# Routed attention heads: the weighted values of all 512 queries in one group of matmuls, read by one pass of each engine

## Chip, core and metric

The kernel runs on one core of one Trainium2 chip. The metric is the device time of one execution in microseconds, compared by the median of several runs.

## The reference

Four layers follow each other on x of 8 batch entries, 512 positions and 256 features: an attention with 16 heads, a product with ternary weights, an attention with a window and grouped keys, and a layer of routed heads. After each comes x + layer(x), normalised. The change touches the last one alone, which the reference computes so (H = 8 heads, E = 8 experts, P = 128):

```
q = jnp.einsum('bsd,hpd->bhsp', x, q_w.reshape(H, P, D))
k = jnp.einsum('bsd,hpd->bhsp', x, k_w.reshape(H, P, D))
xv = jnp.einsum('bsd,hedp->bshep', x, v_w.reshape(H, E, D, P))
v = jnp.einsum('bshep,bshe->bhsp', xv, gate_v)
att = jax.nn.softmax(jnp.einsum('bhqp,bhkp->bhqk', q, k) * SCALE, axis=-1)
ctx = jnp.einsum('bhqk,bhkp->bqhp', att, v)
weighted = ctx[:, :, :, None, :] * gate_o[..., None]
out = jnp.einsum('bshep,hepd->bsd', weighted, o_w.reshape(H, E, P, D))
```

## The kernel before

`first_layers` computes the first three layers and the gates, `routed_heads` the last layer, `last_norm` the final normalisation. `routed_heads` has one program per engine, written out by hand; engines meet by semaphores alone. `heads` (L1307) builds the loop: over pairs of heads (`Fori` over 4), and in it for each of the two heads (`parity`) one copy of the pass for batch entry 0 and a loop over entries 1 to 7 with a second copy. So each engine's code holds four copies of the pass, and 64 passes run. After them `last_outputs` does the outputs of the last pass.

Each product of single-precision numbers is made of three matmuls: every operand is split into a high half, a rounded copy (`hi`, made by ScalarE), and a low half, the rest (`lo`, made by VectorE as original minus high half), and `TERMS` (high x high, high x low, low x high) are summed in PSUM. `split_product` (L1588) issues such a product; line 1594 is its matmul, so most of TensorE's rows have this line and are told apart by tile: `xhlB,whl` are the projections of q and k, `whl,xhlB` the values of the 8 experts, `khl,qhl` the scores, `whl,cT` the outputs. Line 1662 is the transposition of the probabilities, line 1673 the context.

A pass on TensorE goes: projection of q to PSUM bank 1 and of k to bank 0 (`PROJ`), then values and outputs in turn (`TURN`, L1280), between them scores (banks 0, 1), transpositions (banks 2, 3, `TR`), and at the end the context. The outputs in a pass are those of the pass before: they read `cT`, the context of the earlier batch entry, so that TensorE need not stand while `cT` is being made. Values and outputs go through a ring of four banks (4 to 7): a chunk can be written when the engine that read the chunk four places earlier is done (`ring_free`, L1598). VectorE weighs the values by the experts' gates (`weigh`, L1463, into `vacc`) and two of four output chunks (`part`), ScalarE the other two (`weighted`), GpSimd sums them up (`total`, `acc`) and splits a slice of the next head's weights.

Around the change: the probabilities come transposed as four blocks of 128 queries. For each, ScalarE makes the high half of `pT` (L1423) and VectorE the low half (L1525, semaphore `pt_lo`). `context(half)` (L1665) then sums v x pT over four key blocks and three terms for 256 queries: half 0 into columns 0 to 255 of bank 0, half 1 into those of bank 2 (`CTX = (0, 2)`). ScalarE reads each half into the high half of `cT` (`context_hi`, L1426, tile `cT`, L1428), VectorE into the low one (`context_lo`, L1538, L1541, semaphore `ctx_lo`). Behind that VectorE has the reciprocal of the row sums (L1568), the gates of the outputs (`go`, L1570), then in the next pass the copy of its gates (`gs`, L1531) and the low halves of q and k (L1534, L1537). TensorE waits for `ctx_lo` at two places: ahead of k's projection (L1637), whose bank the first half of the context occupies, and ahead of the first outputs (L1614). Before the first pass `cT` is set to zero by VectorE (L1493), which also does the low half of the first head's weights (L1460), `first_split` in three pieces.

Of the kernel before, what the change touches and what calls it, by code (L numbers as in the profile page):

```python
# [1186 lines left out]
def routed_heads(nc, dram, kept):  # L1187
# [5 lines left out]
    with ctx:  # L1193
# [32 lines left out]
        ps = ctx.enter_context(nc.psum_tensor("psB", [P, 8, BANK], F32))  # L1226
        PROJ, TR, CTX, RING = 0, 2, (0, 2), 4
        HALF = T // 2
        VCH, OCH = 2, E // 2
# [158 lines left out]
        def _(act):  # L1388
# [18 lines left out]
            def iteration(parity, before, h, b, previous, i):  # L1407
# [17 lines left out]

                def context_hi(half):  # L1426
                    act.wait_ge(ctx_ps, i * 2 + half + 1)
                    a.activation(cT[:, 0, half * HALF:(half + 1) * HALF], ps[:, CTX[half], 0:HALF], ACT.Copy).then_inc(ctx_hi, 1)  # L1428

# [15 lines left out]
                outputs(3, i)  # L1445
                context_hi(0)
                context_hi(1)

# [7 lines left out]
        def _(dve):  # L1456
# [34 lines left out]

            for half in range(2):
                v.memset(cT[:, half, :].bitcast(F32), 0.0).then_inc(ctx_lo, 1)  # L1493
            v.memset(go[:], 0.0).then_inc(go_ready, 1)
            dve.wait_ge(gates_loaded, 16)

            def iteration(parity, before, h, b, previous, i):
# [39 lines left out]
                v.tensor_tensor(out=khl[:, 1, :], in0=ps[:, PROJ, :], in1=khl[:, 0, :].bitcast(F32), op=ALU.subtract).then_inc(qk_lo, 1)  # L1537
                def context_lo(half):  # L1538
                    cols = slice(half * HALF, (half + 1) * HALF)
                    dve.wait_ge(ctx_hi, i * 2 + half + 1)  # L1540
                    v.tensor_tensor(out=cT[:, 1, cols], in0=ps[:, CTX[half], 0:HALF], in1=cT[:, 0, cols].bitcast(F32),  # L1541
                                    op=ALU.subtract).then_inc(ctx_lo, 1)

# [19 lines left out]
                outputs(3, i)  # L1563
                context_lo(0)
                context_lo(1)

# [13 lines left out]
        def _(pe):  # L1580
# [30 lines left out]
            def outputs(t, i, w, last=False):  # L1611
                if t == 0:

                    pe.wait_ge(ctx_lo, i * 2 + 2)  # L1614
                for pair in range(OCH):
                    c = output_chunk(t, pair, last)
                    ring_free(i, c, last)
                    first = 2 * QW + VW + pair * BANK
                    split_product(ps[:, RING + c % NRING, :],
                                  [(lambda s: cT[:, s, t * P:(t + 1) * P],  # L1620
                                    lambda m: w[:, m, first:first + BANK])]).then_inc(chunk_ps, 1)
# [5 lines left out]
            def iteration(parity, before, h, b, previous, i):  # L1627
# [7 lines left out]
                for n in range(2):  # L1635
                    if n:
                        pe.wait_ge(ctx_lo, i * 2 + 1)  # L1637
                    split_product(ps[:, PROJ + 1 - n, :],
                                  [(lambda s, k=k: weight(s, n * QW + k * FP, FP), lambda m, k=k: xhl[:, m, k, :])
                                   for k in range(DK)]).then_inc(proj_ps, 1)  # L1640
# [23 lines left out]

                def context(half):  # L1665

                    pe.wait_ge(pt_lo, i * NT + 2 * half + 2)
                    k = 0
                    for kt in range(NT):
                        if not half:  # L1670
                            pe.wait_ge(v_lo, i * NT + kt + 1)
                        for st, m in TERMS:
                            last = mm(ps[:, CTX[half], 0:HALF], vhl[:, st, kt, :], pT[:, m, kt, half * HALF:(half + 1) * HALF],  # L1673
                                      start=(k == 0), stop=(k == NT * len(TERMS) - 1))
                            k += 1
# [19 lines left out]
                outputs(3, i, wo)  # L1695
                context(0)
                context(1)

# [97 lines left out]
```

## Time and profile before

| | us |
|---|---|
| median of three runs | 3286.9 |
| lowest, highest | 3277.95, 3290.91 |
| the profiled execution's own time | 3280.64 |
| its span, first to last instruction | 3278.9 |
| TensorE busy (matmul) | 3015.6 (92%) |
| VectorE busy | 2470.4 (75%) |
| ScalarE busy | 1579.5 (48%) |
| GpSimd busy | 1498.7 (46%) |

The routed layer starts at about 1139 us and takes the rest of the span. In a timeline, consecutive instructions of one kind are merged: the first number is the first one's start, the second the time from it to the last one's end, xN the count. A matmul's end is modelled, so starts are compared and not ends. PE is TensorE's matmuls, PEld its weight loads, DVE VectorE, ACT ScalarE, POOL GpSimd, SP the engine that issues transfers.

### The profile page before, as it was taken

How to read it: one execution, taken by the hardware profiler on the slowest of the kernel's cores; microseconds unless marked ns; L12 is line 12 of the kernel's file. 1: busy time of each engine (PE TensorE's matmuls, PEld its weight loads, DVE VectorE, ACT ScalarE, POOL GpSimd, SP SyncE). 2: the span in 40 equal slices, each digit the busy share in tenths (PEclk: the TensorE clock that was granted, in tenths of full speed). 3: DMA queues.
4: the chain of work that ended last, by engine and by line, in shares of the span. 5: the costliest groups of instructions: out<-in, count | busy, mean ns of one | idle time of the engine just before them, and what ended most of it. 6: DMA issues, size and time to landing. Idle time of an engine off the chain costs nothing. (4 is left out here: it accounts for less than half of the span.)

```text
span 3278.9 us, 58476 instructions
## 1 busy us (share of the span) xinstructions
PE 3015.6 (92%) x15506; PEld 2295.5 (70%) x15506; DVE 2470.4 (75%) x6552; ACT 1579.5 (48%) x3806; POOL 1498.7 (46%) x2131
## 2 busy tenths in 40 slices
PE   7898888889877489999999999999999999999995
PEld 4555555555443278888888888888888888888884
DVE  4565576666554378888888888888888888888886
ACT  2456656666654234444444444444444444444444
POOL 2223333333332245555455545545555555555556
PEclk8899999999976589999999999999999999999998
DMA  4222212211100130111011010111010101011011
GB/s 120 79 72 63 83 43 74 91 48 58 44 23 23 65 135 26 38 55 39 34 59 36 28 67 26 38 55 39 26 67 26 38 26 68 26 38 58 35 38 64
DMA packets 61582, 169.71 MB, mean 52 GB/s; under 512 B 12433, under 2 KB 26129, under 8 KB 50705
## 3 DMA queue, kind: packets, MB, share of 16 engines
q1 hardware_dynamic: 61456, 168.28, 14.6%
q8 instruction: 49, 0.80, 0.1%
q14 instruction: 77, 0.62, 0.1%
HBM read 132.06 MB, written 35.65 MB: 51 GB/s over the span
## 5 line engine op out<-in xcount | busy, mean ns | idle before, releaser
L1594 PE MATMUL psB<-whl,cT 128*128 128x512 f32 x3120 | 776.9, 397 | 4.4 <-DVE vacc L1476 3.1
L1594 PE MATMUL psB<-whl,xhlB 128*128 128x512 f32 x3072 | 746.4, 392 | 0.5 <-DVE part L1472 0.3
L1594 PEld LDWEIGHTS psB<-whl,cT 128*128 128x128 f32 x3120 | 579.5, 188 | 143.0 <-DVE vacc L1476 8.0
L1594 PEld LDWEIGHTS psB<-whl,xhlB 128*128 128x128 f32 x3072 | 577.9, 188 | 128.8 <-DVE part L1472 1.8
L1404 ACT ACTIVATE weighted<-psB,go 128x256 f32<-128x256 f32 x1040 | 429.7, 470 | 380.3 <-PE psB L1594 361.0
L1358 POOL TENSOR_TENSOR total<-weighted 128x256 f32<-128x256 f32 x260 | 191.6, 737 | 856.3 <-ACT weighted L1404 822.1
L1476 DVE SCALAR_TENSOR_TENSOR vacc<-psB,gs,vacc 128x128 f32<-128x128 f32 x1536 | 435.2, 342 | 46.0 <-PE psB L1594 41.5
L758 DVE TENSOR_REDUCE nmx<-psA 128x1 f32<-128x128 f32 (+3 forms) x512 | 245.9, 485 | 289.3 <-PE psA L1000 285.4
L1358 POOL TENSOR_TENSOR total<-total,weighted 128x256 f32<-128x256 f32 x520 | 400.6, 770 | 72.9 <-ACT weighted L1404 41.4
L1414 ACT ACTIVATE vhl<-vsum 128x128 fp32r<-128x128 f32 x256 | 79.5, 311 | 467.7 <-DVE vsum L1511 467.7
L584 ACT ACTIVATE pT<-psA 128x384 f32<-128x384 f32 (+1 forms) x384 | 200.1, 522 | 164.7 <-PE psA L1022 131.9
L1476 DVE SCALAR_TENSOR_TENSOR part<-psB,go,part 128x256 f32<-128x256 f32 x520 | 225.4, 474 | 40.7 <-PE psB L1594 40.7
L999 PE MATMUL psA<-k,q 128*128 128x256 f32 (+2 forms) x512 | 224.2, 445 | 24.0 <-DMA q<-k 17.5
L1472 DVE TENSOR_SCALAR part<-psB,go 128x256 f32<-128x256 f32 x520 | 225.8, 475 | 1.0 <-PE psB L1594 0.6
L1418 ACT ACTIVATE probsB<-psB,nmaxB 128x512 f32<-128x512 f32 x256 | 176.3, 689 | 98.1 <-DVE nmaxB L1519 98.1
L1594 PE MATMUL psB<-xhlB,whl 128*128 128x512 f32 x768 | 187.7, 394 | 38.6 <-DVE whl L1460 33.8
L489 POOL TENSOR_SCALAR_AFFINE_SELECT pT<-pT 128x256 f32<-128x256 f32 x256 | 109.5, 434 | 246.1 <-ACT pT L584 245.4
L1369 POOL TENSOR_TENSOR acc<-acc,total 128x256 f32 (+1 forms) x260 | 191.9, 738 | 46.4 <-POOL total L1363 43.6
L1594 PE MATMUL psB<-khl,qhl 128*128 128x512 f32 x768 | 202.9, 399 | 0.0
L1363 POOL TENSOR_TENSOR total<-total,part 128x256 f32<-128x256 f32 x260 | 191.2, 736 | 20.6
L1673 PEld LDWEIGHTS psB<-pTB,vhl 128*128 128x128 f32 x1536 | 192.7, 188 | 5.7
L1673 PE MATMUL psB<-pTB,vhl 128*128 128x256 f32 x1536 | 194.4, 282 | 0.0
(189 smaller groups left out, 5013.4 us busy)
## 6 DMA issues: line engine op xcount, KB each, us to landing
xhlB<-routed_input SPq DMA_DIRECT2D x65, 1024.0 KB, 4.8
stage<-in_wf SPq DMA_DIRECT2D x8, 2304.0 KB, 9.9
split_heads<-raw SPq DMA_DIRECT2D x30, 512.0 KB, 2.8
q<-split_heads SPq DMA_DIRECT2D x192, 64.0 KB, 2.2
k<-split_heads SPq DMA_DIRECT2D x192, 64.0 KB, 2.3
routed_input<-xhl SPq DMA_DIRECT2D x8, 1024.0 KB, 3.9
x_in<-in_x SPq DMA_DIRECT2D x8, 512.0 KB, 3.9
x<-in_x SPq DMA_DIRECT2D x8, 512.0 KB, 4.5
```

The costliest lines, as they stand in the source:

```text
L584: a.activation(pT[:, 2 * g % SLOTS + i, to:to + width], ps[:, bank_of_score(g, s), first:first + width], ACT.Exp).then_inc(exp_ready, 1)
L758: v.tensor_reduce(out=nmx[:, g % 2, column:column + 1], in_=ps[:, MXB[count % 2], 0:(qt + 1) * P], axis=AX.X, op=ALU.max, negate=True).the ...
L999: mm(bank[:, 0:columns], q4[:, head, qt * P:(qt + 1) * P], k4[:, head, 0:columns], start=True, stop=False)
L1358: g.tensor_tensor(out=total[:], in0=weighted[:, 0, :] if k == 1 else total[:], in1=weighted[:, k, :], op=ALU.add).then_inc(added, 1)
L1363: g.tensor_tensor(out=total[:], in0=total[:], in1=part[:, t, 0, :], op=ALU.add).then_inc(added, 1)
L1369: g.tensor_tensor(out=dst, in0=dst, in1=total[:], op=ALU.add).then_inc(added, 1)
L1404: a.activation(weighted[:, k, :], ps[:, RING + c % NRING, e * D:(e + 1) * D], ACT.Copy, scale=go[:, t, 2 * pair + e:2 * pair + e + 1]).the ...
L1418: a.activation(probs[:, qt % 2, :], ps[:, PROJ + qt % 2, :], ACT.Exp, bias=nmax[:, qt:qt + 1], accum_out=rowsum[:, qt:qt + 1]).then_inc(ex ...
L1472: v.tensor_scalar(out=dst, in0=src, scalar1=scale, scalar2=None, op0=ALU.mult).then_inc(gated, 1)
L1476: v.scalar_tensor_tensor(out=dst, in0=src, scalar=scale, in1=dst, op0=ALU.mult, op1=ALU.add).then_inc(gated, 1)
L1594: last = mm(out, stationary(s), moving(m), start=(k == 0), stop=(k == n - 1))
L1673: last = mm(ps[:, CTX[half], 0:HALF], vhl[:, st, kt, :], pT[:, m, kt, half * HALF:(half + 1) * HALF], start=(k == 0), stop=(k == NT * len( ...
```

## The change

The context of all 512 queries becomes one group of twelve matmuls of 512 columns in bank 2, in place of two groups of twelve matmuls of 256 columns in banks 0 and 2. ScalarE and VectorE each read it in one pass of 512 columns in place of two of 256. TensorE's wait ahead of the context is for all four low halves of `pT` at once. The wait ahead of k's projection is gone. The memset of `cT` becomes one instruction, and the semaphores `ctx_ps`, `ctx_hi` and `ctx_lo` count once per pass.

```diff
--- before.py
+++ after.py
@@ -1224,8 +1224,7 @@
         total = sb("total", [P, D])
         ident = sb("identB", [P, P])
         ps = ctx.enter_context(nc.psum_tensor("psB", [P, 8, BANK], F32))
-        PROJ, TR, CTX, RING = 0, 2, (0, 2), 4
-        HALF = T // 2
+        PROJ, TR, CTX, RING = 0, 2, 2, 4
         VCH, OCH = 2, E // 2
         CHUNKS = NT * (VCH + OCH)
         NRING = 4
@@ -1423,9 +1422,9 @@
                     a.activation(pT[:, 0, :, qt * P:(qt + 1) * P], ps[:, TR + qt % 2, :].rearrange("p (k q) -> p k q", q=P),
                                  ACT.Copy).then_inc(pt_hi, 1)
 
-                def context_hi(half):
-                    act.wait_ge(ctx_ps, i * 2 + half + 1)
-                    a.activation(cT[:, 0, half * HALF:(half + 1) * HALF], ps[:, CTX[half], 0:HALF], ACT.Copy).then_inc(ctx_hi, 1)
+                def context_hi():
+                    act.wait_ge(ctx_ps, i + 1)
+                    a.activation(cT[:, 0, :], ps[:, CTX, :], ACT.Copy).then_inc(ctx_hi, 1)
 
                 outputs(0, i)
                 value_hi(0)
@@ -1443,8 +1442,7 @@
                 probs_hi(2)
                 probs_hi(3)
                 outputs(3, i)
-                context_hi(0)
-                context_hi(1)
+                context_hi()
 
             def last_outputs(i):
                 for t in range(NT):
@@ -1489,8 +1487,7 @@
                 v.tensor_tensor(out=part[:, t, 0, :], in0=part[:, t, 0, :], in1=part[:, t, 1, :], op=ALU.add).then_inc(gated, 1)
 
 
-            for half in range(2):
-                v.memset(cT[:, half, :].bitcast(F32), 0.0).then_inc(ctx_lo, 1)
+            v.memset(cT[:].rearrange("p a t -> p (a t)").bitcast(F32), 0.0).then_inc(ctx_lo, 1)
             v.memset(go[:], 0.0).then_inc(go_ready, 1)
             dve.wait_ge(gates_loaded, 16)
 
@@ -1535,11 +1532,9 @@
                                        op0=ALU.mult, op1=ALU.subtract).then_inc(qk_lo, 1)
                 dve.wait_ge(qk_hi, i * 2 + 2)
                 v.tensor_tensor(out=khl[:, 1, :], in0=ps[:, PROJ, :], in1=khl[:, 0, :].bitcast(F32), op=ALU.subtract).then_inc(qk_lo, 1)
-                def context_lo(half):
-                    cols = slice(half * HALF, (half + 1) * HALF)
-                    dve.wait_ge(ctx_hi, i * 2 + half + 1)
-                    v.tensor_tensor(out=cT[:, 1, cols], in0=ps[:, CTX[half], 0:HALF], in1=cT[:, 0, cols].bitcast(F32),
-                                    op=ALU.subtract).then_inc(ctx_lo, 1)
+                def context_lo():
+                    dve.wait_ge(ctx_hi, i + 1)
+                    v.tensor_tensor(out=cT[:, 1, :], in0=ps[:, CTX, :], in1=cT[:, 0, :].bitcast(F32), op=ALU.subtract).then_inc(ctx_lo, 1)
 
                 values(0)
                 outputs(0, i)
@@ -1561,8 +1556,7 @@
                 probs_lo(2)
                 probs_lo(3)
                 outputs(3, i)
-                context_lo(0)
-                context_lo(1)
+                context_lo()
 
                 dve.wait_ge(exp_ready, i * NT + NT)
                 link(v.reciprocal(out=rinv[:], in_=rowsum[:]))
@@ -1611,7 +1605,7 @@
             def outputs(t, i, w, last=False):
                 if t == 0:
 
-                    pe.wait_ge(ctx_lo, i * 2 + 2)
+                    pe.wait_ge(ctx_lo, i + 1)
                 for pair in range(OCH):
                     c = output_chunk(t, pair, last)
                     ring_free(i, c, last)
@@ -1633,8 +1627,6 @@
                 pe.wait_ge(w_split, h * B + 1)
                 pe.wait_ge(x_loaded, i * 16 + 16)
                 for n in range(2):
-                    if n:
-                        pe.wait_ge(ctx_lo, i * 2 + 1)
                     split_product(ps[:, PROJ + 1 - n, :],
                                   [(lambda s, k=k: weight(s, n * QW + k * FP, FP), lambda m, k=k: xhl[:, m, k, :])
                                    for k in range(DK)]).then_inc(proj_ps, 1)
@@ -1662,15 +1654,14 @@
                         last = nc.tensor.transpose(ps[:, TR + qt % 2, k * P:(k + 1) * P], probs[:, qt % 2, k * P:(k + 1) * P], ident[:])
                     last.then_inc(t_ps, 1)
 
-                def context(half):
-
-                    pe.wait_ge(pt_lo, i * NT + 2 * half + 2)
+                def context():
+
+                    pe.wait_ge(pt_lo, i * NT + NT)
                     k = 0
                     for kt in range(NT):
-                        if not half:
-                            pe.wait_ge(v_lo, i * NT + kt + 1)
+                        pe.wait_ge(v_lo, i * NT + kt + 1)
                         for st, m in TERMS:
-                            last = mm(ps[:, CTX[half], 0:HALF], vhl[:, st, kt, :], pT[:, m, kt, half * HALF:(half + 1) * HALF],
+                            last = mm(ps[:, CTX, :], vhl[:, st, kt, :], pT[:, m, kt, :],
                                       start=(k == 0), stop=(k == NT * len(TERMS) - 1))
                             k += 1
                     last.then_inc(ctx_ps, 1)
@@ -1693,8 +1684,7 @@
                 transposes(2)
                 transposes(3)
                 outputs(3, i, wo)
-                context(0)
-                context(1)
+                context()
 
             def last_outputs(i):
                 for t in range(NT):
```

On TensorE the end of the pass stands so before, in the loop over batch entries (`whl,cT` is the last output chunk, `pTB,vhl` the context):

```order
L1594 MATMUL psB<-whl,cT 128x512 [waits scaled]
L1594 MATMUL psB<-whl,cT 128x512 x2
L1673 MATMUL psB<-pTB,vhl 128x256 [waits v_lo,pt_lo]
L1673 MATMUL psB<-pTB,vhl 128x256 x2
L1673 MATMUL psB<-pTB,vhl 128x256 [waits v_lo]
L1673 MATMUL psB<-pTB,vhl 128x256 x2
L1673 MATMUL psB<-pTB,vhl 128x256 [waits v_lo]
L1673 MATMUL psB<-pTB,vhl 128x256 x2
L1673 MATMUL psB<-pTB,vhl 128x256 [waits v_lo]
L1673 MATMUL psB<-pTB,vhl 128x256 x2
L1673 MATMUL psB<-pTB,vhl 128x256 [waits pt_lo]
L1673 MATMUL psB<-pTB,vhl 128x256 x11
```

and now:

```order
L1588 MATMUL psB<-whl,cT 128x512 [waits scaled]
L1588 MATMUL psB<-whl,cT 128x512 x2
L1664 MATMUL psB<-pTB,vhl 128x512 [waits v_lo,pt_lo]
L1664 MATMUL psB<-pTB,vhl 128x512 x2
L1664 MATMUL psB<-pTB,vhl 128x512 [waits v_lo]
L1664 MATMUL psB<-pTB,vhl 128x512 x2
L1664 MATMUL psB<-pTB,vhl 128x512 [waits v_lo]
L1664 MATMUL psB<-pTB,vhl 128x512 x2
L1664 MATMUL psB<-pTB,vhl 128x512 [waits v_lo]
L1664 MATMUL psB<-pTB,vhl 128x512 x2
```

The 24 matmuls became 12, and the second wait for `pt_lo` went into the first. The start of the pass on TensorE (projections `xhlB,whl`, then values `whl,xhlB`) before:

```order
L1633 ISA
L1634 ISA [waits w_split]
L1594 MATMUL psB<-xhlB,whl 128x512 [waits x_loadedB]
L1594 MATMUL psB<-xhlB,whl 128x512 x5
L1637 ISA
L1594 MATMUL psB<-xhlB,whl 128x512 [waits ctx_lo]
L1594 MATMUL psB<-xhlB,whl 128x512 x5
L1609 ISA
L1594 MATMUL psB<-whl,xhlB 128x512 [waits gated]
L1594 MATMUL psB<-whl,xhlB 128x512 x5
```

and now:

```order
L1627 ISA
L1628 ISA [waits w_split]
L1588 MATMUL psB<-xhlB,whl 128x512 [waits x_loadedB]
L1588 MATMUL psB<-xhlB,whl 128x512 x11
L1603 ISA
L1588 MATMUL psB<-whl,xhlB 128x512 [waits gated]
L1588 MATMUL psB<-whl,xhlB 128x512 x5
```

The wait for `ctx_lo` between the projections is gone. On ScalarE and on VectorE the only difference in a pass is that two instructions that write `cT` became one, at the same place.

## Rows read from the trace of the kernel before

**Rows 1.** Busy time by stretches (length; busy us per engine, instructions; granted clock; DMA), routed loop.

```profile
2800.00:3200.00 400.00, 400.00 (x1988) 335.14 (x1987) 347.24 (x931) 180.67 (x450) 209.38 (x272) 1.00 0.11 40
```

**Rows 2.** Timeline of one pass (start us, us, engine, line, op, count), blocks on TensorE.

```profile
1401.59 0.88 DVE L1476 SCALAR_TENSOR_TENSOR part<-psB,go,part 128x256 f32<-128x256 f32 x2 [0.61 <-PE psB L1594]
...
1416.25 3.04 PE L1673 MATMUL psB<-pTB,vhl 128*128 128x256 f32 x24
...
1419.12 2.88 PE L1594 MATMUL psB<-xhlB,whl 128*128 128x512 f32 x12
...
1421.84 2.89 PE L1594 MATMUL psB<-whl,xhlB 128*128 128x512 f32 x12
...
1424.57 2.96 PE L1594 MATMUL psB<-whl,cT 128*128 128x512 f32 x12
...
1427.37 2.92 PE L1594 MATMUL psB<-whl,xhlB 128*128 128x512 f32 x12
```

**Rows 3.** Timeline around the context's start, in two passes.

```profile
1414.75 1.27 DVE L1525 TENSOR_TENSOR pTB<-psB,pTB 128x512 fp32r<-128x512 f32 x2
...
1416.02 3.05 PEld L1673 LDWEIGHTS psB<-pTB,vhl 128*128 128x128 f32 x24
...
1641.01 1.28 DVE L1525 TENSOR_TENSOR pTB<-psB,pTB 128x512 fp32r<-128x512 f32 x2
...
1642.16 0.42 PEld L1673 LDWEIGHTS psB<-pTB,vhl 128*128 128x128 f32 x2
```

**Rows 4.** Timeline: a weight load after a wait, and one without.

```profile
1419.01 2.57 PEld L1594 LDWEIGHTS psB<-xhlB,whl 128*128 128x128 f32 x12
...
3234.42 0.42 DVE L1541 TENSOR_TENSOR cT<-psB,cT 128x256 fp32r<-128x256 f32 x1 [0.94 <-ACT cT L1428]
...
3234.90 1.22 PEld L1594 LDWEIGHTS psB<-whl,cT 128*128 128x128 f32 x6 [1.14 <-DVE cT L1541]
```

**Rows 5.** Line 1525, low halves of pT: VectorE's idle time before them (us, times).

```profile
  ACT pTB L1423: 7.3, 29
```

**Rows 6.** Groups by shape, routed loop (busy us, mean ns | idle before).

```profile
L1541 DVE TENSOR_TENSOR cT<-psB,cT 128x256 fp32r<-128x256 f32 x127 | 53.5, 421 | 62.3 <-ACT cT L1428 61.8
...
L1428 ACT ACTIVATE cT<-psB 128x256 fp32r<-128x256 f32 x127 | 48.8, 385 | 99.6 <-PE psB L1673 99.6
...
L1410 ACT ACTIVATE khl<-psB 128x512 fp32r<-128x512 f32 x63 | 37.8, 599 | 48.0 <-PE psB L1594 48.0
```

**Rows 7.** Timeline of VectorE behind the context.

```profile
1419.74 0.42 DVE L1541 TENSOR_TENSOR cT<-psB,cT 128x256 fp32r<-128x256 f32 x1 [1.01 <-ACT cT L1428]
...
1422.68 0.69 DVE L1537 TENSOR_TENSOR khl<-psB,khl 128x512 fp32r<-128x512 f32 x1 [0.42 <-ACT khl L1410]
...
1424.86 1.12 DVE L1476 SCALAR_TENSOR_TENSOR vacc<-psB,gs,vacc 128x128 f32<-128x128 f32 x4 [0.33 <-PE psB L1594]
```

**Rows 8.** Who waited for whom, 1400 to 3200 (us in total, times, longest).

```profile
DVE gs L1531 <- issue: 9.3, 3, 3.2
...
PE psB L1594 <- DVE vacc L1476: 3.1, 3, 1.1
```

**Rows 9.** Entry of the routed loop: one stretch, then timeline.

```profile
1158.80:1165.00 6.20, 6.13 (x14) 4.79 (x15) 2.73 (x9) 0.60 (x1) 0.00 (x0) 0.50 1.06 426
...
1151.15 2.92 PE L1594 MATMUL psB<-xhlB,whl 128*128 128x512 f32 x6 [33.84 <-DVE whl L1460]
...
1158.87 2.93 PE L1594 MATMUL psB<-xhlB,whl 128*128 128x512 f32 x6 [4.80 <-DVE cT L1493]
...
1159.79 0.69 DVE L1534 SCALAR_TENSOR_TENSOR qhl<-psB,qhl 128x512 fp32r<-128x512 f32 x1
...
1168.77 2.89 PE L1594 MATMUL psB<-whl,xhlB 128*128 128x512 f32 x12
...
1170.96 0.74 POOL L1358 TENSOR_TENSOR total<-weighted 128x256 f32<-128x256 f32 x1 [28.76 <-DMA stage<-in_wf]
```

**Rows 10.** Timeline of VectorE in a pass with a pause.

```profile
1469.96 1.13 DVE L1476 SCALAR_TENSOR_TENSOR vacc<-psB,gs,vacc 128x128 f32<-128x128 f32 x4 [0.37 <-DVE vacc L1476]
```

## Prediction

> **What bounds the kernel now.** I read the times first, then the busy time by stretches, then the timeline of one pass through the routed loop, then who waited for whom, and last the entry into the loop. In the 400 us from 2800 TensorE is busy 400.00 us at a granted clock of 1.00, that is at its upper level of 2.4 GHz, with VectorE at 347, GpSimd at 209 and ScalarE at 181 us [rows 1]. So the loop is bound by TensorE's own instructions, and an edit is worth what it takes off TensorE, or what wait it gives TensorE. One pass (one head, one batch entry) takes about 32.3 us and is run 64 times, as the copies of the loop show: 4 pairs of heads, 2 heads each, 8 batch entries.
>
> Inside a pass the context block (24 matmuls of 256 columns) starts at 1416.25 and the next block at 1419.12: 2.87 us. The blocks of twelve 512-column matmuls around it start at 1419.12, 1421.84, 1424.57 and 1427.37, so they take 2.72 (projections), 2.73 (values) and 2.80 us (outputs) [rows 2].
>
> **The change part by part.**
>
> *Context as one group of twelve 512-column matmuls.* It was 24 matmuls at 0.12 us each; a block of twelve costs 2.72 to 2.80 us by its neighbours [rows 2]. The projection block resembles it most (a 512-column moving operand split in high and low half, few groups), the output block resembles it in having a wait before every third matmul, as the new context has. I take the middle, 2.76: 0.11 us less, or 64 x 0.115 = **-7.4 us**. Ends: 2.72 gives -9.8, 2.83 (the output block with a little over) gives -2.6. What the row shows is that a 512-column matmul is spaced at 0.227 us and more. The Trainium skill ("TensorE: Matmul & The Clock Gate", section "Step-by-step: what each phase is for") puts the back-to-back gap at about 216 ns for 512 columns, by which this term would be 64 x 0.28 = -17.9 us; no block of rows 2 reaches it.
>
> *The wait for the last quarter of the probabilities.* Before, the first half of the context waited for two of the four low halves of pT, the second half for all four. Now the first matmul waits for all four. In the pass at 1416 VectorE ends the last low half at 1414.75 + 1.27 = 1416.02, and TensorE loads the block's first weights at 1416.02 as well, the matmul following at 1416.25 [rows 3]. How late may VectorE be? From a VectorE end to the weight load that waits for it: 3234.42 + 0.42 = 3234.84 to 3234.90, so 0.05. From a weight load to a matmul that waits for nothing else: 1419.01 to 1419.12, so 0.11 [rows 4, 2]. The matmul could thus start 0.16 after VectorE's end, at 1416.18, before the 1416.25 at which its predecessor lets it: 0.07 to spare (0.06 with roundings), and nothing is lost. But in other passes VectorE is later: in the one at 1642 it ends at 1641.01 + 1.28 = 1642.29, and the load stands at 1642.16, 0.13 earlier [rows 3]. There the matmul moves back by 0.13 + 0.16 - 0.23 = 0.06 to 0.07. Those are passes in which the first low half waits noticeably for ScalarE's, 29 of them [rows 5]: 29 x 0.07 = **+2.0 us**. Ends: nothing, if they vanish with a code that is an instruction shorter, and +6.4 if all 64 passes become late ones, at 0.10 each.
> Queued behind that wait on TensorE is the context alone, and then the projections of the next pass; a lost 0.07 us is lost for all. VectorE's own lead does not depend on it, since TensorE last held it in the second output block (0.61 us before 1401.59 [rows 2]), 14 us earlier.
>
> *One ScalarE pass and one VectorE pass of 512 columns for two of 256 each.* ScalarE: two of 0.385 become one like khl's 0.599. VectorE: two of 0.421 become one like khl's 0.69 [rows 6, 7]. The halves went first beside the matmuls of the second half; now both whole passes stand behind the last matmul. The low half of cT is ready 0.21 + 0.27 = 0.48 us later after the context's end. TensorE needs it for the next outputs, which begin at 1424.57; the old end was 1419.74 + 0.42 = 1420.16 and the new one is some 1420.5 [rows 2, 7]. 4 us cover it. Behind it on VectorE stand the reciprocal, the gates, and qhl's and khl's low halves: 0.48 late, of which khl's wait for ScalarE (0.42) takes most and the wait in the values (0.33) the rest [rows 7]. Cost 0 in 60 passes. If that cover went, each tenth of a microsecond would cost 6.4 us.
>
> *Where that cover is missing.* At the return of the loop over pairs of heads, VectorE stands idle before the gates' copy with no releaser, 9.3 us in 3 passes, and there TensorE ends up waiting for VectorE's value operations, 3 times, up to 1.1 us [rows 8]. VectorE reaches the branch 0.48 later: 3 x 0.48 = **+1.4 us**. And after the last context TensorE waits outright for the low half (3234.90 [rows 4]): **+0.5 us**.
>
> *The wait of the second projection is gone.* It was for the first half of cT, since that half's context lay in the bank that khl's projection writes. In the steady loop nothing waits there: the first half's passes lay beside the second half's matmuls. So nothing is gained there. But on entering the loop it is met only by a memset that VectorE does after splitting 2048 columns of weights: TensorE stands idle 4.80 us, until 1158.87 [rows 9]. After the change it goes straight on: the first six matmuls started at 1151.15 and ran 2.92 us, about 0.2 of which overlaps a follower, so khl's projection starts at 1153.9. The granted clock is 0.50 there, that is 1.2 GHz [rows 9]; I estimate 512 columns at a column per cycle, 0.427 us, so projection and values last 18 x 0.427 until 1161.6, outputs next, whose wait for the whole memset is met by then (half of it was done at 1158.87). Then VectorE is the later one: qhl's low half stays at 1159.79, khl's follows at 1160.5, the eight value operations from 1161.2 (four take 1.12 [rows 7]), the sum at 1163.5, the first output pair until some 1164.5, and only then is the bank free that the next values write. They began at 1168.77 [rows 9], so **-4.2 us**. Ends: -5.2 (TensorE alone: 1158.87 - 1153.87 and 0.2 for a first matmul's slow start), and 0, if GpSimd, whose first sum still ends at 1170.96 + 0.74 [rows 9] since it waits for weights to land, holds ScalarE and through it TensorE. I take the middle one: ScalarE has a buffer for each of its four results of an output block, so GpSimd can hold it in the second block only, and TensorE two blocks later.
> The new sequencer work on TensorE (one register operation more before the scores, one less before the projection) lies beside matmuls: 0. GpSimd's and SP's queues are unchanged.
>
> **Sum:** -7.4 + 2.0 + 1.4 + 0.5 - 4.2 = **-7.7 us**. Against the profiled execution's own 3280.64 us that makes 3272.9. The median of the three runs shown is 3286.9, 6.3 above it, and against it the forecast is **3279.2 us**, 0.23% less. A measurement of this kernel can tell about 0.5% (16.4 us) from no change.
>
> **The rivals.**
> 1. *The context waits in every pass (slower).* The place is the weight load that now waits for the last low half. VectorE's code gets shorter by an instruction in each copy of the pass, and VectorE has pauses that no other engine ends, and whose place may depend on where its code lies: one of 0.37 us at 1469.96 [rows 10]. If such a pause stood ahead of the low halves in every pass, TensorE would lose 0.37 - 0.06 = 0.31 each, 19.8 us, in place of the 2.0: -7.7 - 2.0 + 19.8 = +10.1, **3297.0 us**. It decides from the point at which the wait eats the rest of the sum: 9.7/64 = 0.15 of loss, 0.21 of lateness. Against it: in 35 of 64 passes VectorE is on the dot. Chance 0.07.
> 2. *Matmuls at a column per cycle (clearly faster).* At the granted 2.4 GHz 512 columns would be 0.213 us, the block 2.56, 0.31 less than now, 64 times: -19.8 for the -7.4, in all -20.1, **3266.8 us**. For it: the new block writes one bank from start to end, without the change of bank that the outputs have. Against it: the values and projections of rows 2 write a bank with six matmuls in a row and still take 0.227. Chance 0.04. By the gap of the cited page the time would be 3268.7.
> 3. *Nothing gained in the loop.* The new block takes 2.83 and the late passes are more: -2.6 + 6.4 + 1.9 - 4.2 = +1.5, **3288.4 us**. For it: the outputs' 2.80 is from groups with a wait before each third matmul, as here. Chance 0.17.
> 4. *That the change does not do what it says* is excluded by the order: twelve matmuls, one pass each.
> The forecast has the rest, 0.72.
>
> **How the numbers follow.** The forecast's own terms span -9.8 + 0 + 1.9 - 5.2 = -13.1 to, with nothing at the entry or as rival 3, some +1.5, so 3273.8 to 3288.4. The three runs shown spread from 3277.95 to 3290.91, so I add about 5 us on either side: 3269 to 3293 holds the forecast, rival 3 and part of rival 2. Faster by over 0.5% needs -16.4: rival 2, and a run's scatter on the lower end, 0.08. Slower by over 0.5% needs rival 1 with scatter on top, 0.05. The rest, 0.87, is within 0.5%.
>
> **What would show it.** Right: a context block of 2.72 to 2.80 us; TensorE's longest wait at the loop's entry gone and the next values begun near 1164.5 of that trace's time; the first context weight load 0.05 behind VectorE's last low half or at its old place, whichever is later; VectorE's wait before khl's low half shrunk to almost nothing; three waits at the loop's return each half a microsecond longer. Wrong: a context block near 2.6 or above 2.87, more than 0.1 us of TensorE idle before most contexts, or ScalarE held by GpSimd in the first pass.

## The result, and the profile after

The changed kernel takes **3276.66 us** (median of 7 runs, 3267.85 to 3277.82); the kernel before, on the same chip, 3284.18 (7 runs). The ratio is 0.9969, with a 95% interval of 0.9955 to 0.9983: faster by 0.31%, inside the 0.5% that the forecast called no measurable change. In a later comparison the same two kernels gave 3274.71 and 3281.28, ratio 0.998 (0.9971 to 0.9989).

The profiled execution of the changed kernel took 3267.85 us, span 3266.1, against 3280.64 and 3278.9 before. Of these 12.8 us, 4.6 lie ahead of the routed layer, where no instruction differs: TensorE's first routed matmul stands at 1146.51 in place of 1151.15 [rows 9], and in the profiles of all the runs below it lies anywhere from 1146.5 to 1159.1. The change is to be judged from there on: 3278.9 - 1151.15 = 2127.8 before, 3266.1 - 1146.51 = 2119.6 after, **-8.2 us**; the later profile of the same kernel gave 2119.6 again. The forecast's sum was -7.7.

The page, busy us by engine, against 3015.6, 2470.4, 1579.5 and 1498.7 of the table ahead:

```profile
PE 3002.8 (92%) x14738; PEld 2248.4 (69%) x14738; DVE 2468.2 (76%) x6487; ACT 1569.3 (48%) x3742; POOL 1500.5 (46%) x2131
```

The same 400 us by stretches. TensorE is still never idle, at a granted clock of 1.00, with fewer instructions [rows 1]:

```profile
2800.00:3200.00 400.00, 400.00 (x1836) 327.74 (x1835) 344.57 (x917) 175.44 (x429) 213.45 (x276) 1.00 0.10 37
```

Timeline of one pass (start us, us, engine, line, operation, count):

```profile
1439.47 2.96 PE L1664 MATMUL psB<-pTB,vhl 128*128 128x512 f32 x12
...
1442.27 2.89 PE L1588 MATMUL psB<-xhlB,whl 128*128 128x512 f32 x12
...
1442.47 0.60 ACT L1427 ACTIVATE cT<-psB 128x512 fp32r<-128x512 f32 x1 [1.88 <-PE psB L1664]
...
1443.10 0.69 DVE L1537 TENSOR_TENSOR cT<-psB,cT 128x512 fp32r<-128x512 f32 x1 [1.61 <-ACT cT L1427]
...
1447.73 2.96 PE L1588 MATMUL psB<-whl,cT 128*128 128x512 f32 x12
```

The context block takes 1442.27 - 1439.47 = 2.80 us, where it took 2.87 [rows 2]. The low half of `cT` is ready at 1443.10 + 0.69 = 1443.79, 1.52 us after the next block's start (1.04 before) and 3.94 ahead of the outputs that read it: the cover is there. The start of that block:

```profile
1437.99 1.27 DVE L1522 TENSOR_TENSOR pTB<-psB,pTB 128x512 fp32r<-128x512 f32 x2
...
1439.31 0.35 PEld L1664 LDWEIGHTS psB<-pTB,vhl 128*128 128x128 f32 x2
...
1439.47 0.39 PE L1664 MATMUL psB<-pTB,vhl 128*128 128x512 f32 x1
```

VectorE ends the last low half at 1439.26, the weight load stands 0.05 behind it and the matmul 0.16 behind the load. Before, that distance was 0.23 [rows 2, 3]: TensorE could load its weights ahead. So the load now hangs on VectorE in every pass, but the matmul needs it only 0.11 ahead [rows 4], and 0.05 are left. How often VectorE was late in the low halves, and who waited (us, times):

```profile
L1522 DVE TENSOR_TENSOR pTB<-psB,pTB x256: 673/679/694, 1172.8 to 3216.8; 128x512 fp32r<-128x512 f32 x128
...
  ACT pTB L1422: 0.8, 4
...
  PEld psB L1664: 1.1, 5
```

4 waits in place of 29 [rows 5]. The waits of the loop, 1390 to 3190 (us in total, times, longest), against [rows 8]:

```profile
DVE gs L1528 <- issue: 7.6, 3, 2.6
...
PE psB L1588 <- DVE vacc L1474: 4.1, 3, 1.4
...
DVE khl L1534 <- ACT khl L1409: 4.0, 19, 0.3
```

The entry by stretches, against [rows 9]:

```profile
1149.00:1150.00 1.00, 1.00 (x4) 0.80 (x3) 0.00 (x0) 0.61 (x1) 0.00 (x0) 0.50 1.05 430
1150.00:1151.00 1.00, 1.00 (x5) 0.75 (x4) 0.00 (x0) 1.00 (x1) 0.00 (x0) 0.78 1.02 414
1151.00:1152.00 1.00, 1.00 (x6) 0.84 (x5) 0.67 (x1) 1.00 (x3) 0.00 (x0) 1.00 1.03 410
```

And its timeline:

```profile
1146.51 4.83 PE L1588 MATMUL psB<-xhlB,whl 128*128 128x512 f32 x12 [33.84 <-DVE whl L1458]
...
1154.83 1.66 PE L1588 MATMUL psB<-whl,cT 128*128 128x512 f32 x6 [0.77 <-DVE cT L1490]
...
1157.51 2.00 PE L1588 MATMUL psB<-whl,cT 128*128 128x512 f32 x6 [1.01 <-DVE vacc L1474]
...
1159.65 3.03 PE L1588 MATMUL psB<-whl,xhlB 128*128 128x512 f32 x12
...
1167.65 1.35 ACT L1403 ACTIVATE weighted<-psB,go 128x256 f32<-128x256 f32 x3 [1.97 <-POOL total L1357]
...
1168.54 1.66 PE L1588 MATMUL psB<-whl,xhlB 128*128 128x512 f32 x6 [0.31 <-ACT weighted L1403]
```

The twelve projection matmuls run through. The granted clock is 0.50 up to 1150, 0.78 in the microsecond after it and 1.00 from 1151 on, so it rises to its upper level during the last of them (before, with the stop of 4.80 between the two sixes, it was still the lower one until 1165), and TensorE gets to the outputs so early that it waits for the memset (0.77) and for VectorE's values (1.01).

**Where the 8.2 us lie.** Three marks in either trace: the first routed matmul, the first context, the last context matmul. Entry 1190.3 - 1151.15 = 39.1 before, 1181.8 - 1146.51 = 35.3 after: -3.9. Loop: 3233.7 - 1190.3 = 2043.4 before, 3220.3 - 1181.8 = 2038.5 after: -4.9. The wait of the last outputs: 0.93 before, 1.41 after, +0.5. Together -8.3. The line of the context with two of the marks, and the last outputs in the timeline, first before and then after:

```profile
L1673 PE MATMUL psB<-pTB,vhl x1536: 278/282/287, 1190.3 to 3233.7; 128*128 128x256 f32 x192
...
3234.90 1.43 PE L1594 MATMUL psB<-whl,cT 128*128 128x512 f32 x5 [0.93 <-DVE cT L1541]
```

```profile
L1664 PE MATMUL psB<-pTB,vhl x768: 388/395/498, 1181.8 to 3220.3; 128*128 128x512 f32 x192
...
3222.11 4.24 PE L1588 MATMUL psB<-whl,cT 128*128 128x512 f32 x17 [1.41 <-DVE cT L1537]
```

Within the loop a regular pass went from 32.286 to 32.200 us (the distance from one context's start to the next), -0.086: 0.075 of it is the context block (medians 2.875 and 2.800), 0.012 the output block ahead of it (2.881 and 2.869). The three passes over a loop return went from 34.39, 34.36 and 34.31 to 34.59, 34.55 and 34.63.

One more piece of the loop's gain lies in four passes alone. The pause of 0.37 us in VectorE [rows 10] came four times before, once for every 16 passes, and not once after. VectorE's list of waits before has it:

```profile
DVE vacc L1476 <- DVE vacc L1476: 1.5, 4, 0.4
```

Behind the one at 1469.96 TensorE's next output block lasts from 1474.33 to 1477.28, which is 2.95 us; the same block takes 2.80 in the passes without a pause. Four times 0.15 is 0.6 us.

### The profile page after: what moved, and what is told of

The parts are those of the page before. It is cut to its first block and busy times, and to the rows that moved or that the text cites. A ratio compares the mean times of both kernels' runs of the same rounds, so it can differ in the third digit from the quotient of the medians.

```text
span 3266.1 us, 56811 instructions
## 1 busy us (share of the span) xinstructions
PE 3002.8 (92%) x14738; PEld 2248.4 (69%) x14738; DVE 2468.2 (76%) x6487; ACT 1569.3 (48%) x3742; POOL 1500.5 (46%) x2131
## 5 line engine op out<-in xcount | busy, mean ns | idle before, releaser
L1588 PEld LDWEIGHTS psB<-xhlB,whl 128*128 128x128 f32 x768 | 145.4, 190 | 65.7 <-issue 34.1
L1664 PE MATMUL psB<-pTB,vhl 128*128 128x512 f32 x768 | 190.0, 396 | 0.0
```

The lines of the kernel that those rows point to most:

```text
L1588: last = mm(out, stationary(s), moving(m), start=(k == 0), stop=(k == n - 1))
L1664: last = mm(ps[:, CTX, :], vhl[:, st, kt, :], pT[:, m, kt, :], start=(k == 0), stop=(k == NT * len(TERMS) - 1))
```

## The experiments

"Entry" and "loop" are the two stretches above; they can be read to 0.1 us where whole runs scatter by 10. A "regular pass" is one that crosses no loop return, and its time is the median.

**1. The entry alone.** The kernel before, with the memset of `cT` ahead of the third piece of the weights' split:

```diff
             for n, cols in enumerate(FIRST):
+                if n == 2:
+                    for half in range(2):
+                        v.memset(cT[:, half, :].bitcast(F32), 0.0).then_inc(ctx_lo, 1)
                 dve.wait_ge(w_hi0, n + 1)
...
-            for half in range(2):
-                v.memset(cT[:, half, :].bitcast(F32), 0.0).then_inc(ctx_lo, 1)
```

> The kernel before, with VectorE's memset of cT moved ahead of its third weight split; nothing else. My theory: the gain at the loop's entry comes from the wait for that memset alone. Then the time from TensorE's first routed matmul to the first context falls from 39.1 us to about 35.3, as in the changed kernel, and the passes stay at 32.29 us: in all 3 to 4 us less than before (ratio 0.999). Rival: the entry's gain needs the merged context or its other bank too; then less than 1 us is gained here.

3277.55 us (10 runs), ratio 0.9982 (0.9972 to 0.9991). Timeline of TensorE:

```profile
1150.53 4.76 PE L1595 MATMUL psB<-xhlB,whl 128*128 128x512 f32 x12 [33.88 <-DVE whl L1463]
1155.12 2.89 PE L1595 MATMUL psB<-whl,xhlB 128*128 128x512 f32 x12
...
1185.29 3.04 PE L1674 MATMUL psB<-pTB,vhl 128*128 128x256 f32 x24
```

Entry 34.8 in place of 39.1, loop 2044.5 (before 2043.4). So the entry's part needs neither the merging nor the freed bank: taking away the wait for the memset is enough, and three moved lines do that.

**2. All but the merged matmuls.** The changed kernel with the context in 24 matmuls of 256 columns again, but in one bank and read in one pass:

```diff
-                    k = 0
-                    for kt in range(NT):
-                        pe.wait_ge(v_lo, i * NT + kt + 1)
-                        for st, m in TERMS:
-                            last = mm(ps[:, CTX, :], vhl[:, st, kt, :], pT[:, m, kt, :],
+                    for half in range(2):
+                        cols = slice(half * T // 2, (half + 1) * T // 2)
+                        k = 0
+                        for kt in range(NT):
+                            if not half:
+                                pe.wait_ge(v_lo, i * NT + kt + 1)
+                            for st, m in TERMS:
+                                last = mm(ps[:, CTX, cols], vhl[:, st, kt, :], pT[:, m, kt, cols],
```

> The changed kernel with the context again as 24 matmuls of 256 columns, two groups one after the other in one bank, one read by each engine as in the change. Theory: the gain per pass is TensorE's alone; then the context block goes back from 2.80 to 2.875 us and a pass from 32.20 to 32.28, 4.5 us more than the changed kernel over the loop, while the entry keeps its 35.3 us. Rival: the pass got shorter because VectorE and ScalarE have one operation less; then passes stay at 32.20.

3280.18 us (10), ratio 0.9986 (0.9975 to 0.9997). Timeline of TensorE:

```profile
1614.32 3.03 PE L1667 MATMUL psB<-pTB,vhl 128*128 128x256 f32 x24
...
1617.19 2.92 PE L1588 MATMUL psB<-xhlB,whl 128*128 128x512 f32 x12
1619.95 2.89 PE L1588 MATMUL psB<-whl,xhlB 128*128 128x512 f32 x12
```

The block is 2.87 again, a regular pass 32.300, 0.10 more than in the changed kernel; loop 2046.4, of which 1.4 is one loop return that was longer than the others; entry 35.2. Of the 0.10, 0.065 is the context block. The rest lies in the projections behind it, which take 1619.95 - 1617.19 = 2.76 here and in most passes of this run, against 2.72 in the kernels before and after, though their code is the same. The gain in the context block comes from TensorE's fewer matmuls, none of it from the single passes of ScalarE and VectorE.

**3. The late wait alone**, in the kernel before:

```diff
-                    pe.wait_ge(pt_lo, i * NT + 2 * half + 2)
+                    pe.wait_ge(pt_lo, i * NT + NT)
```

> The kernel before, with the first half of the context waiting for all four low halves of pT as in the change; VectorE's code is as before. Theory (the prediction's +2.0 us term): in the some 29 passes in which VectorE is 0.12 us late TensorE loses 0.06 us, 2 us in all, and the weight load ahead of the context moves to 0.05 behind VectorE's end in every pass. Rival: this wait costs nothing even there, since TensorE has more slack than 0.06 us; then the loop's total stays within 0.3 us.

3283.92 us (10), ratio 1.0003 (0.9993 to 1.0014): whole runs don't resolve it. The trace does. The low halves' waits and waiters, then the timeline of a late pass:

```profile
  ACT pTB L1423: 7.0, 28
...
  PEld psB L1673: 6.7, 28
```

```profile
1576.15 1.28 DVE L1525 TENSOR_TENSOR pTB<-psB,pTB 128x512 fp32r<-128x512 f32 x2
...
1577.48 1.13 PEld L1673 LDWEIGHTS psB<-pTB,vhl 128*128 128x128 f32 x9 [0.23 <-DVE pTB L1525]
```

28 late passes with blocks of 2.93 in place of 2.875, 28 x 0.055 = 1.5 us, and a loop of 2046.7 in place of 2043.4, 3.3 more. The other 1.8 lie in the projections behind the context: that block takes 2.755 on average in place of 2.725 (64 x 0.030 = 1.9), as in experiment 2. In experiment 1, in which nothing of the loop was edited, it took 2.741, and the loop was 1.1 longer. So a block whose code nobody touched can move by 0.03 from one kernel to the next, 2 us in a loop; why is open. The forecast's term of +2.0 for the late passes was near for VectorE's old timing (1.5); the changed kernel has another.

**4. The waits inside the block.** Rival 3 rested on the waits ahead of every third matmul. The changed kernel with one wait for all four low halves of v:

```diff
+                    pe.wait_ge(v_lo, i * NT + NT)
                     pe.wait_ge(pt_lo, i * NT + NT)
...
-                        pe.wait_ge(v_lo, i * NT + kt + 1)
```

> The changed kernel with one wait for all of v's low halves ahead of the context, in place of one before every third matmul. Theory W: the 0.233 us between matmuls in the context and the outputs, against 0.227 in the projections and values, comes of the waits before each third matmul; then the context block falls from 2.80 to about 2.72 us and the loop by 5 us. Rival: it comes of something else (the operands); then the block stays at 2.80 and the time the same.

3276.19 us (7), ratio 0.9966 (0.9955 to 0.9978), loop 2039.7. The block did not fall to the projections' 2.72; it grew:

```profile
1611.44 2.98 PE L1664 MATMUL psB<-pTB,vhl 128*128 128x512 f32 x12
...
1614.26 2.89 PE L1588 MATMUL psB<-xhlB,whl 128*128 128x512 f32 x12
```

2.82, with the matmuls still 0.232 apart from start to start. The weight load now stands 0.115 behind VectorE in place of 0.053, since the block's two waits come in a row ahead of it; that used up the spare 0.05 and a little more. Taking away three waits inside the block gained nothing, and the theory that they make the 2.80 fell.

**5. How much lateness the block bears.** The changed kernel with a VectorE instruction of 0.27 us, whose result nobody reads, ahead of the last low half:

```diff
                 probs_lo(2)
+                v.memset(extra[:], 0.0)
                 probs_lo(3)
```

> The changed kernel with a memset of 256 columns on VectorE, for nothing, ahead of the last low half of pT; I estimate 0.27 us from the 0.485 us of 512 columns and the 0.085 us of 32. Theory (rival 1's price): the context waits for VectorE in every pass, and all but 0.05 us of the lateness is lost: a pass of 32.42 us in place of 32.20, the loop 14 us longer, the time above the kernel before. Rival: VectorE makes it up, or TensorE has more slack than 0.05 us; then a pass grows by less than 0.1 us.

3286.58 us (10) against 3281.63 before, ratio 1.0018 (1.0007 to 1.0029). Timeline of one pass, then the idle time before the context's weight loads and the context's line:

```profile
1576.28 0.76 PEld L1666 LDWEIGHTS psB<-pTB,vhl 128*128 128x128 f32 x4 [0.34 <-DVE pTB L1523]
```

```profile
  DVE pTB L1523: 22.9, 64
...
L1666 PE MATMUL psB<-pTB,vhl x768: 392/394/503, 1187.6 to 3237.9; 128*128 128x512 f32 x192
```

The low half ends 0.22 later against TensorE, and each pass grows by 32.373 - 32.200 = 0.173: what exceeds 0.05 is lost outright, in all 64 passes. Loop 3237.9 - 1187.6 = 2050.3, 11.8 more. This is rival 1 made to happen, at 0.17 a pass in place of the 0.31 that it supposed.

**6. The wait ahead of k's projection kept**, in the changed kernel:

```diff
                 for n in range(2):
+                    if n:
+                        pe.wait_ge(ctx_lo, i + 1)
```

> The changed kernel with the wait ahead of k's projection kept, now for the whole low half of cT. In the changed kernel that half is ready 1.52 us after the projections begin, and k's projection begins 1.36 us after. Theory: TensorE then waits in every pass, 1.52 + 0.05 + 0.11 - 1.36 = 0.32 us, 20 us in the loop, and the entry's gain of 3.9 us goes as well: about 24 us more than the changed kernel, 0.5% more than before. So merging the halves is worth anything only because the bank of k's projection is left free. Rival: the wait is hidden as before; then only the entry's 3.9 us are lost.

3299.61 us (6), ratio 1.0054 (1.0035 to 1.0073). Timeline of a pass, and the waits of the loop:

```profile
1589.68 3.23 PE L1588 MATMUL psB<-xhlB,whl 128*128 128x512 f32 x12
...
1590.50 0.69 DVE L1537 TENSOR_TENSOR cT<-psB,cT 128x512 fp32r<-128x512 f32 x1 [1.52 <-ACT cT L1427]
...
1591.25 1.22 PEld L1588 LDWEIGHTS psB<-xhlB,whl 128*128 128x128 f32 x6 [0.47 <-DVE cT L1537]
```

```profile
PEld psB L1588 <- DVE cT L1537: 25.7, 55, 0.5
```

k's projection has to wait for a low half that is ready 1.5 us after the block's start, while q's projection lasts 1.36: a pass takes 32.572, +0.37, and the loop 2060.6, +22.1; the entry's wait is back too, entry 39.7. The forecast gave the removal of this wait nothing in the loop. That is right against the kernel before, where nothing waited there. But with the single passes of 512 columns the wait, had it stayed, would have cost more than everything else earned, so the freed bank is what lets them be merged.

**7. Which operand makes 2.80.** Projections and values take 2.72, context and outputs 2.80. The changed kernel with the context's stationary operand taken from the weights (first diff, one run), and with its moving operand from there (second, one run); the weighted values are then not the attention's:

```diff
-                            last = mm(ps[:, CTX, :], vhl[:, st, kt, :], pT[:, m, kt, :],
+                            last = mm(ps[:, CTX, :], weight(st, kt * FP, FP), pT[:, m, kt, :],
```

```diff
-                            last = mm(ps[:, CTX, :], vhl[:, st, kt, :], pT[:, m, kt, :],
+                            last = mm(ps[:, CTX, :], vhl[:, st, kt, :], weight(m, kt * T, T),
```

> The changed kernel with the context's stationary operand taken from the weights' tile whl in place of vhl, so that the context is not the attention's; everything else runs as it does. Looked for: why context and outputs are spaced at 0.232 us a matmul and projections and values at 0.227. Theory S: the stationary operand decides; then the block falls from 2.80 to about 2.73 us. Rival M: the moving one decides; then it stays at 2.80.

> The changed kernel with the context's moving operand taken from the weights' tile whl in place of pT, so that the context is not the attention's; everything else runs as it does. Theory M: the moving operand decides the spacing; then the block falls from 2.80 to about 2.73 us. Theory S (the stationary one decides): it stays at 2.80, as in the outputs, which stream whl as well.

3276.32 and 3268.49 us. Blocks of 2.80 and 2.796, matmuls 0.233 and 0.231 apart (from the starts of single matmuls, as above), loops 2040.8 (1.6 of it one loop return that was longer than the others) and 2037.6. Exchanging either operand alone for `whl` does not make the block faster. What the two fast blocks share is `xhl`. So the first output block of a pass was given `xhl` as stationary operand in place of `cT` (its sums are then not the outputs'; one run):

```diff
-                                  [(lambda s: cT[:, s, t * P:(t + 1) * P],
+                                  [(lambda s: xhl[:, s, 0, :P] if t == 0 and not last else cT[:, s, t * P:(t + 1) * P],
```

> The changed kernel with xhl as the stationary operand of the first output block of a pass in place of cT, so that these outputs are not the layer's. All pairs of operands spaced at 0.227 us have xhl as one of the two; those without it are at 0.230 to 0.234. Theory: xhl decides, and the first output block falls to 2.73 us while the second stays at 2.80. Rival: it is something else in the output blocks; then both stay at 2.80.

3266.44 us, a regular pass 32.117 (-0.083). Timeline of TensorE:

```profile
1576.15 8.35 PE L1588 MATMUL psB<-whl,xhlB 128*128 128x512 f32 x36
1584.34 1.53 PE L1588 MATMUL psB<-khl,qhl 128*128 128x512 f32 x6
1585.71 2.96 PE L1588 MATMUL psB<-whl,cT 128*128 128x512 f32 x12
1588.50 2.92 PE L1588 MATMUL psB<-whl,xhlB 128*128 128x512 f32 x12
```

Values, the changed outputs and values again: 36 matmuls in 8.19 us, in place of 8.27, so the output block went from 2.80 to 2.72. The next one, still with `cT`, takes 2.79. So in one and the same place of the pass the exchange of `cT` for `xhl` takes 0.08 us off twelve matmuls. Whether it is the place of `xhl` in memory or its contents was not told apart.

That `xhl` alone decides, as the expectation has it, is not so. The six scores at 1584.34 have no `xhl` and are done in 1.37 us, 0.228 apart; the same product behind the transpositions takes 1.48. And blocks with `xhl` are not always at 2.72: values behind an output block take 2.75 to 2.76 (2.76 in [rows 2], at 1427.37), since their first five matmuls stand 0.224 to 0.236 apart and only the rest 0.227, and the projections take 2.76 in most passes of experiments 2 and 3. What ran just before a block counts too, and the cause is open.

**8. Both gains together.** The changed kernel with the early memset of experiment 1:

```diff
+                if n == 2:
+                    v.memset(cT[:].rearrange("p a t -> p (a t)").bitcast(F32), 0.0).then_inc(ctx_lo, 1)
...
-            v.memset(cT[:].rearrange("p a t -> p (a t)").bitcast(F32), 0.0).then_inc(ctx_lo, 1)
```

> The changed kernel with VectorE's memset of cT ahead of its third weight split. At the entry TensorE waits 0.77 us for the memset and then for VectorE's value operations, which stand behind it. Theory: both come 0.9 us earlier, the length of the memset, and the first context stands 34.5 us after TensorE's first routed matmul in place of 35.3, less what GpSimd takes back, since its first sum stays where it is. Rival: GpSimd takes back all; then 35.3 stays. In either case no more than 1 us.

3277.9 us (11), ratio 0.9987 (0.9978 to 0.9996), beside the changed kernel itself again:

> The changed kernel itself once more, beside the others on this chip: passes of 32.20 us, 8 us less than before from TensorE's first routed matmul to the end.

3274.71 (11), 0.998 (0.9971 to 0.9989): no gain that whole runs show; from the first routed matmul to the end it is 2119.2 in place of 2119.6. The memset's 0.77 us are gone:

```profile
1148.23 4.72 PE L1589 MATMUL psB<-xhlB,whl 128*128 128x512 f32 x12 [33.97 <-DVE whl L1460]
...
1158.20 2.00 PE L1589 MATMUL psB<-whl,cT 128*128 128x512 f32 x6 [1.10 <-DVE vacc L1476]
1160.34 3.02 PE L1589 MATMUL psB<-whl,xhlB 128*128 128x512 f32 x12
...
1169.96 1.66 PE L1589 MATMUL psB<-whl,xhlB 128*128 128x512 f32 x6 [1.05 <-ACT weighted L1403]
```

The next values begin 12.11 us after the first routed matmul in place of 13.14, but ten microseconds later TensorE waits 1.05 in place of 0.31 for ScalarE, which GpSimd holds, whose first sum waits for weights to land. Of 1.03 gained, 0.74 are given back; entry 35.0 in place of 35.3.

**9. Was it the count of VectorE's instructions?** The changed kernel with a 32-column memset that nobody reads ahead of `context_lo`, so that VectorE has as many instructions in a pass as before:

```diff
                 def context_lo():
+                    v.memset(extra[:], 0.0)
```

> The changed kernel with a memset of 32 columns (0.09 us) on VectorE, for nothing, just ahead of its wait for cT's high half, where it is idle for 1.5 us. It gives each copy of the pass on VectorE one instruction more, as many as in the kernel before. Theory: VectorE's pauses of 0.1 to 0.4 us, which made 29 passes late before, come from where the code lies; then they come back in some passes, TensorE's period is above 32.25 us there, and the loop is 1 to 4 us longer. Rival: they don't depend on the length of the code; then all passes stay at 32.20.

3277.28 us (one run), a regular pass 32.22, loop 2040.5. Low halves:

```profile
  ACT pTB L1423: 1.3, 5
```

5 late ones, not 29, and none of the four pauses of 0.37 us either. The count alone does not bring them back; what did away with them stays open. The loop is 2.0 longer than the changed kernel's all the same: 0.02 in each pass lie in the output block ahead of the context (2.889 in place of 2.869), 0.45 in the loop returns.

## Why the prediction was right, and where its steps missed

**The sum** was -7.7, the traces give -8.2, the medians -7.5 (first comparison) and -6.6 (second). The absolute time, 3276.66 for 3279.2, differs mostly because the median of the kernel before settled at 3284.18 and not at the 3286.9 of three runs. But two of the terms missed by about 2 us each, with opposite signs, and two pieces of the gain were not forecast at all. That the sum still came so near is luck.

- **The context block, -7.4: too large.** The step that failed is "I take the middle, 2.76". The block took 2.80, the output block's value, so 64 x 0.075 = -4.8. I averaged in the 2.72 of the projections; exchanging one operand moves a block between these two values (experiment 7). My reason for the resemblance to the outputs, the waits ahead of every third matmul, was wrong as well (experiment 4).
- **Late passes, +2.0: too large.** The mechanism is real: experiment 3 shows it in 28 passes, experiment 5 in all, and the spare time is 0.05 where I worked out 0.06 to 0.07. But after the change only 4 or 5 passes are late, some +0.3. I had this case as the lower end of the term ("nothing, if they vanish").
- **The single passes cost nothing: right.** The low half is 0.48 later, with 3.94 us of cover; VectorE's wait before khl's low half shrank from 0.42 to between 0 and 0.25, the list of waits shows 4.0 us in 19 times. Experiment 6 prices the cover, had it been missing by one block: +22.
- **Loop returns, +1.4: measured +1.0.** TensorE's waits for `vacc` there went from 3.1 to 4.1 us in three. **Tail, +0.5:** measured +0.48.
- **The removed wait is worth nothing in the loop and 4.2 at the entry: -3.9 measured.** The next values were forecast for 1164.5 of the time of before; they came 13.14 after the first routed matmul, which is 1164.3. Yet the way there was another: I left TensorE at 1.2 GHz, and it reached 2.4 GHz at the end of the projections; it then waited for the memset, which I had ruled out, and for VectorE, which I had made the later one. GpSimd's hold, which I put at nothing for TensorE, was 0.31; experiments 1 and 8 show it growing to 0.89 and 1.05 as soon as the entry gets shorter. ScalarE held by GpSimd in the first pass, for 1.97 us, was one of the signs that I had named for being wrong.
- **Together:** -4.8 for the context, -0.8 for the output block ahead of it (64 x 0.012, not forecast), -0.6 for the four pauses of VectorE that are gone (not forecast), +0.3, +1.0, +0.5, -3.9: -8.3 for the -8.2. All of it is read from profiles of single executions; the two of the changed kernel agree (loops of 2038.5 and 2038.4).

**The rivals.** The first (the context waits in every pass) stood nearer than it looked: the load hangs on VectorE in all 64 passes, with 0.05 us to spare. The second did not come: no block of twelve in the loop is below 2.72. The Trainium skill ("TensorE: Matmul & The Clock Gate", section "Step-by-step: what each phase is for") puts the back-to-back gap for 512 columns at about 216 ns. The steadiest blocks here stand at 227 from start to start, so here the measurement decides. The third had the block nearly right (2.83 for 2.80) and the late passes wrong.

## What to carry to other kernels

Where TensorE is the bound, fusing matmuls from 256 to 512 columns is worth only what the spacing shows, here 0.075 us in 12. Blocks of one shape took from 2.72 to 2.80 us here, with their operands and with what ran before them: where neighbours disagree so, carry both ends into the sum and not the middle. Merging two reads of PSUM into one makes its result later for whoever waits on it; find that reader first, and move the buffer if the cover is missing. A gain at an entry into a loop is capped by the next engine that is late there (VectorE, then GpSimd), so price the second wait before adding up the first.

## What the runs showed of the hardware

- Twelve 512-column matmuls with a weight load each took 2.80 us with `cT` and 2.72 us with `xhl` as stationary operand, in the same place of the pass and at the same granted clock of 1.00 (experiment 7). Blocks of unedited code took 2.72 in some kernels and 2.76 in others (the projections of experiments 2 and 3). The cause of neither is known.
- A weight load starts 0.053 us behind the VectorE instruction that it waits for; with a second wait directly ahead of it, 0.115.
- At the entry the granted clock rose to 2.4 GHz between 1150 and 1151 where TensorE was going through its projections without a stop, and was still 0.50 until 1165 where a stop of 4.80 us lay between them [rows 9].
- Four pauses of 0.37 us in VectorE, which no other engine ended, made TensorE's next output block 0.15 us longer each time. They stood at the same place in all three kernels that have the old code of VectorE's pass, and in none of those that have the new one.
- At a return of the outer loop VectorE stands still for 2.5 to 3.2 us with no releaser: 9.3 us in 3 before [rows 8], 7.6 after. The Trainium skill ("Runtime: NRT & Kernel Launch", section "Instruction fetch mechanics") says that a taken branch to code outside the pages held has to fetch it before going on. The returns' idle time agrees with that. No run here shows the fetch itself.
